# A two-layer recurrent attention and expert kernel: the order of the calls on all four engines is changed

## The diff under test

The calls in the head, the iteration and the tail of the four engines' lists are put in another order; on GpSimd the tail stays as it was. Each call keeps its operations, buffers and waits, so only the place of a wait in its engine's list differs. On TensorE the m_down calls start after m_up 4, where they started after m_up 8, and a_sT goes from before l_expert 5 to behind l_attT. On ScalarE the m_high calls are spread among the m_silu calls. On VectorE the m_scale calls come closer together, and what feeds the comb tiles (a_tot, a_den) and the statistics of layer 1 (l_aggr) comes earlier. On GpSimd m_low 0 goes ahead of a_rstd, a_comb ahead of l_sum 1 and l_rstd ahead of l_sum 2. The iterations, and the end of VectorE's tail (heads and the other tails are left out):

```diff
--- before
+++ after
@@ TensorE: iteration @@
             def iteration(i):
                 m_up(i, 0)
                 m_up(i, 1)
                 m_bcast(i, 1)
+                l_qkv(i - 1, 0)
                 m_up(i, 2)
                 l_hid(i - 1)
-                l_qkv(i - 1, 0)
+                m_up(i, 3)
                 m_bcast(i, 2)
-                m_up(i, 3)
                 m_up(i, 4)
+                m_down(i, 0)
+                m_up(i, 5)
+                m_bcast(i, 3)
+                m_up(i, 6)
                 l_logits(i - 1)
-                m_up(i, 5)
-                m_up(i, 6)
-                m_bcast(i, 3)
+                m_bcast(i, 4)
+                m_up(i, 7)
+                m_down(i, 1)
+                m_bcast(i, 5)
                 a_xT(i + 1)
-                m_up(i, 7)
                 m_up(i, 8)
-                m_down(i, 0)
                 l_qkv(i - 1, 1)
-                m_bcast(i, 4)
-                m_down(i, 1)
+                m_bcast(i, 6)
+                m_down(i, 2)
                 l_qkv(i - 1, 2)
                 l_expert(i - 1, 0)
-                m_bcast(i, 5)
+                m_bcast(i, 7)
                 a_prj(i + 1)
-                m_down(i, 2)
+                m_down(i, 3)
+                m_bcast(i, 8)
+                m_down(i, 4)
+                a_kvg(i + 1)
                 l_qkv(i - 1, 3)
-                m_bcast(i, 6)
-                m_down(i, 3)
-                a_kvg(i + 1)
-                m_bcast(i, 7)
                 l_expert(i - 1, 1)
-                m_down(i, 4)
-                m_bcast(i, 8)
-                a_wei(i + 1)
                 m_down(i, 5)
                 l_expert(i - 1, 2)
+                l_expert(i - 1, 3)
                 m_down(i, 6)
                 a_state(i + 1)
                 m_down(i, 7)
+                a_wei(i + 1)
                 m_down(i, 8)
-                l_expert(i - 1, 3)
+                l_expert(i - 1, 4)
                 a_out(i + 1)
-                l_expert(i - 1, 4)
                 m_pT(i)
+                l_ctx(i - 1)
                 l_qT(i - 1)
-                l_ctx(i - 1)
-                a_sT(i + 1)
                 l_expert(i - 1, 5)
+                l_expert(i - 1, 6)
                 l_nd(i - 1)
                 a_comb(i + 1)
-                l_expert(i - 1, 6)
                 l_expert(i - 1, 7)
                 l_attT(i - 1)
+                a_sT(i + 1)
                 l_proj(i - 1)
                 l_xT(i)
 
...
@@ ScalarE: iteration @@
             def iteration(i):
                 m_silu(i, 0)
+                m_high(i, 0)
                 m_silu(i, 1)
-                m_high(i, 0)
                 m_silu(i, 2)
+                l_v(i - 1, 0)
+                m_silu(i, 3)
+                m_silu(i, 4)
+                m_high(i, 1)
+                m_high(i, 2)
                 l_relu(i - 1)
-                m_high(i, 1)
-                m_silu(i, 3)
-                l_v(i - 1, 0)
-                m_silu(i, 4)
                 m_silu(i, 5)
+                m_high(i, 3)
                 m_silu(i, 6)
                 m_silu(i, 7)
+                m_high(i, 4)
+                a_xh(i + 1)
+                l_v(i - 1, 1)
                 m_silu(i, 8)
-                a_xh(i + 1)
-                m_high(i, 2)
-                l_v(i - 1, 1)
+                m_high(i, 5)
                 l_exp(i - 1, 0)
-                m_high(i, 3)
                 l_v(i - 1, 2)
+                a_prj(i + 1)
                 l_exp(i - 1, 1)
-                m_high(i, 4)
-                a_prj(i + 1)
+                m_high(i, 6)
                 l_v(i - 1, 3)
+                m_high(i, 7)
                 l_exp(i - 1, 2)
-                m_high(i, 5)
-                m_high(i, 6)
-                m_high(i, 7)
                 l_exp(i - 1, 3)
+                a_exp(i + 1)
                 m_high(i, 8)
                 a_state(i + 1)
-                a_exp(i + 1)
...
@@ VectorE: iteration @@
             def iteration(i):
+                a_stats(i + 1)
                 m_scale(i, 1)
-                a_stats(i + 1)
                 a_aggr(i + 1)
                 m_scale(i, 2)
                 a_norm(i + 1)
+                m_scale(i, 3)
                 l_top8(i - 1)
-                l_max(i - 1, 0)
-                m_scale(i, 3)
+                m_scale(i, 4)
                 l_topi(i - 1)
                 l_mask(i - 1)
+                l_max(i - 1, 0)
+                m_scale(i, 5)
                 l_subtract(i - 1, 0)
                 l_max(i - 1, 1)
-                m_scale(i, 4)
                 a_xl(i + 1)
+                m_scale(i, 6)
+                m_scale(i, 7)
+                l_prod(i - 1, 0)
                 l_subtract(i - 1, 1)
                 l_max(i - 1, 2)
-                m_scale(i, 5)
-                l_prod(i - 1, 0)
+                m_scale(i, 8)
+                a_kvg(i + 1)
                 l_subtract(i - 1, 2)
-                m_scale(i, 6)
+                a_top8(i + 1)
                 l_max(i - 1, 3)
-                m_scale(i, 7)
-                a_kvg(i + 1)
-                a_top8(i + 1)
+                l_prod(i - 1, 1)
                 l_subtract(i - 1, 3)
-                m_scale(i, 8)
-                l_prod(i - 1, 1)
-                l_total(i - 1)
-                a_wm(i + 1)
-                l_recip(i - 1)
                 a_topi(i + 1)
                 l_prod(i - 1, 2)
-                l_softmax(i - 1)
+                l_total(i - 1)
                 a_onehot(i + 1)
                 l_prod(i - 1, 3)
+                a_tot(i + 1)
+                l_recip(i - 1)
+                a_wm(i + 1)
+                a_den(i + 1)
+                l_softmax(i - 1)
                 m_pT(i)
+                l_prod(i - 1, 4)
+                m_x1(i)
                 a_ohs(i + 1)
-                a_tot(i + 1)
-                l_prod(i - 1, 4)
-                a_den(i + 1)
-                m_x1(i)
+                l_stats(i)
                 l_ctx(i - 1)
-                l_stats(i)
+                l_aggr(i)
                 l_prod(i - 1, 5)
+                l_prod(i - 1, 6)
                 l_dinv(i - 1)
                 l_attm(i - 1)
-                l_aggr(i)
-                l_prod(i - 1, 6)
                 l_prod(i - 1, 7)
...
@@ VectorE: tail, from its last l_xl on @@
                 l_attT(B - 2)
-                l_norm(B - 1)
                 l_xl(B - 1)
                 l_sg(B - 2)
+                l_max(B - 1, 0)
+                l_subtract(B - 1, 0)
                 l_top8(B - 1)
-                l_max(B - 1, 0)
                 l_topi(B - 1)
                 l_mask(B - 1)
-                l_subtract(B - 1, 0)
+                l_prod(B - 1, 0)
+                l_prod(B - 1, 1)
                 l_max(B - 1, 1)
                 l_subtract(B - 1, 1)
-                l_prod(B - 1, 0)
+                l_prod(B - 1, 2)
                 l_max(B - 1, 2)
-                l_prod(B - 1, 1)
                 l_subtract(B - 1, 2)
                 l_max(B - 1, 3)
-                l_prod(B - 1, 2)
                 l_subtract(B - 1, 3)
                 l_prod(B - 1, 3)
                 l_total(B - 1)
+                l_recip(B - 1)
                 l_prod(B - 1, 4)
-                l_recip(B - 1)
                 l_softmax(B - 1)
...
@@ GpSimd: iteration @@
             def iteration(i):
+                m_low(i, 0)
                 a_rstd(i + 1)
-                m_low(i, 0)
                 m_low(i, 1)
                 m_low(i, 2)
                 m_low(i, 3)
                 m_low(i, 4)
                 m_low(i, 5)
                 m_low(i, 6)
+                a_lsh(i + 1)
                 m_low(i, 7)
-                a_lsh(i + 1)
+                a_e12(i + 1)
                 m_low(i, 8)
                 l_sum(i - 1, 0)
-                a_e12(i + 1)
-                l_sum(i - 1, 1)
                 a_w12(i + 1)
                 a_comb(i + 1)
+                l_sum(i - 1, 1)
+                l_rstd(i)
                 l_sum(i - 1, 2)
-                l_rstd(i)
                 l_sum(i - 1, 3)
```

More of the change, by code:

```diff
@@ L525, in head @@
                 m_up(0, 0)
+                m_up(0, 1)
+                a_wei(0)
                 a_kvg(0)
-                a_wei(0)
-                m_up(0, 1)
                 a_state(0)
+                m_up(0, 2)
                 a_out(0)
-                m_up(0, 2)
-                a_sT(0)
                 m_up(0, 3)
                 m_up(0, 4)
+                a_sT(0)
                 a_comb(0)
                 m_up(0, 5)
+                m_up(0, 6)
                 m_bcast(0, 1)
-                m_up(0, 6)
                 m_up(0, 7)
+                m_up(0, 8)
                 m_bcast(0, 2)
-                m_up(0, 8)
+                m_down(0, 0)
                 a_xT(1)
                 m_bcast(0, 3)
-                m_down(0, 0)
+                m_down(0, 1)
                 m_bcast(0, 4)
-                m_down(0, 1)
                 a_prj(1)
@@ L549, in head @@
```

(165 more changed lines are left out.)

## The program it belongs to

```python
xn = _layernorm(x)
# layer 0: causal attention without a softmax, head size 8, tiled 16 times; proj
q, k, v = split(xn @ qkv_w.T + qkv_b)
s = tile(where(tril, q @ k.T, 0) @ v, 16) @ proj_w.T + proj_b
# layer 0: a shared expert and 8 experts of 128 x 128, weighted by a top-2 softmax of a gate
shared = silu(xn @ sh_up_w + sh_up_b) @ sh_down_w + sh_down_b
ye = silu(xn @ up_w[e] + up_b[e]) @ down_w[e] + down_b[e]
x = x + s * silu(sum_e(comb[e] * ye) + shared)
xn = _layernorm(x)
# layer 1: linear attention, q and k each through a softmax over 8 columns, 16 heads
out = (q @ (k.T @ v)) / (q . sum(k)) + q
s = out @ Wp.T + bp
# layer 1: one expert of 8, chosen by a two-layer router
sel = argmax(relu(xn @ W1 + b1) @ W2 + b2)
x = x + s * silu(xn @ expert_W[sel] + expert_b[sel])
```

## Baseline

| what | value |
|---|---|
| median of three executions | 346.82 us (344.58 to 349.81) |
| the profiled execution: time, span | 346.4 us, 344.6 us |
| PE busy | 298.7 us (87%) |
| PEld busy | 231.3 us (67%) |
| VectorE busy | 252.5 us (73%) |
| GpSimd busy | 233.1 us (68%) |
| ScalarE busy | 193.9 us (56%) |
| share of the chain that ended last: GpSimd, issue, PE, ScalarE, VectorE | 44%, 26%, 11%, 8%, 7% |

### Its profile

The page is one execution under the profiler, slowest core; times in us unless marked ns, Lnnn a source line. Parts: engine busy times, 40 slices in busy tenths (PEclk is TensorE's granted clock), DMA queues, the critical chain, the costliest instruction groups (busy, mean ns, idle before and its releaser), DMA issues.

```text
span 344.6 us, 5591 instructions
## 1 busy us (share of the span) xinstructions
PE 298.7 (87%) x1576; PEld 231.3 (67%) x1576; DVE 252.5 (73%) x806; ACT 193.9 (56%) x343; POOL 233.1 (68%) x291
## 2 busy tenths in 40 slices
PE   1679899998899979997899979997999889967872
PEld 0446648877687758876787758875787668756641
DVE  3666387799668977798669966897769946982682
ACT  2598638952586427942796347841894267602320
POOL 5538624498658975698648965798549866892194
PEclk9999999999999999999999999999999999995799
DMA  7900000000100001000100001000100010000011
GB/s 212 313 11 0 2 2 2 1 0 2 30 2 2 1 0 34 0 0 2 31 1 2 2 1 30 1 3 0 32 1 1 2 30 0 2 2 0 2 30 30
DMA packets 7284, 7.06 MB, mean 20 GB/s; under 512 B 812, under 2 KB 5828, under 8 KB 7254
## 3 DMA queue, kind: packets, MB, share of 16 engines
q1 hardware_dynamic: 7254, 6.71, 6.5%
HBM read 4.61 MB, written 2.10 MB: 19 GB/s over the span
## 4 chain that ended last, share of the span: by engine, by line
POOL 44%; issue 26%; PE 11%; ACT 8%; DVE 7%; DMA 2%; POOLq 1%; SPq 1%; DVEq 0%; ACTq 0%
POOL act_l L1528 19%; POOL sum L1536 9%; PE bank L298 9%; POOL sum L1541 8%; DVE xn L999 3%; ACT act_s L756 3%; POOL rs L1481 2%; POOL sel L1546 2%; DMA sel<-sels 2%; PE bank L308 2%; DVE st L983 2%; ACT L726 1%; POOL ve L1477 1%; DVE mv L988 1%; POOL ohw L1507 1%
## 5 line engine op out<-in xcount | busy, mean ns | idle before, releaser
L1528 POOL TENSOR_TENSOR act_l<-act_c,act_h 128x512 fp32r<-128x512 f32 x64 | 81.7, 1293 | 39.7 <-ACT act_h L703 39.7
L756 ACT ACTIVATE act_s<-bank,vec 128x512 f32<-128x512 f32 x72 | 48.7, 687 | 13.8 <-PE bank L298 13.6
L1098 DVE TENSOR_TENSOR act_c<-act_s,bank 128x512 f32<-128x512 f32 x64 | 43.7, 683 | 15.2 <-PE bank L298 7.8
L1536 POOL TENSOR_TENSOR sum<-prod 128x512 f32<-128x512 f32 x32 | 40.9, 1278 | 13.6 <-DVE prod L1233 13.6
L703 ACT ACTIVATE act_h<-act_c 128x512 fp32r<-128x512 f32 x64 | 39.1, 623 | 11.5 <-PE bank L298 9.8
L1233 DVE TENSOR_TENSOR prod<-bank,mask 128x512 f32<-128x512 f32 x64 | 43.4, 681 | 0.8 <-PE bank L298 0.3
L1541 POOL TENSOR_TENSOR sum<-sum 128x256 f32<-128x256 f32 x32 | 31.3, 977 | 2.5
L298 PE MATMUL bank<-xh,wup_h 128*128 128x512 f32 x72 | 31.6, 439 | 1.5 <-ACT act_s L756 1.4
L298 PE MATMUL bank<-act_h,wdn_h 128*128 128x512 f32 x72 | 30.3, 421 | 1.6 <-POOL act_l L1528 1.6
L298 PE MATMUL bank<-xl,wup_h 128*128 128x512 f32 x72 | 28.6, 398 | 0.0
L298 PE MATMUL bank<-xh,wup_l 128*128 128x512 f32 x72 | 28.6, 397 | 0.0
(11 more groups left out here) (175 smaller groups left out, 753.1 us busy)
## 6 DMA issues: line engine op xcount, KB each, us to landing
out<-xs SPq DMA_DIRECT2D x8, 256.0 KB, 2.3
wup<-w_up SPq DMA_DIRECT2D x1, 576.0 KB, 3.7
wdn<-w_dn SPq DMA_DIRECT2D x1, 576.0 KB
wex<-w_ex SPq DMA_DIRECT2D x1, 512.0 KB
cst<-consts SPq DMA_DIRECT2D x1, 281.5 KB, 2.9
xs<-x SPq DMA_DIRECT2D x1, 256.0 KB, 2.9
wqkv<-w_qkv SPq DMA_DIRECT2D x1, 192.0 KB
wpj<-w_pj SPq DMA_DIRECT2D x1, 64.0 KB, 2.7
```

Of the source, the lines that this page charges most:

```text
L756: nc.scalar.activation(act_s[k][:, :], UP[k % 2][:, :], ACT.Silu, bias=vec[:, V_UP + e:V_UP + e + 1]).then_inc(s_silu, 1)
L1098: v.tensor_tensor(act_c[k % NC][:, :], act_s[k][:, :], CB[:, :], ALU.mult).then_inc(s_scaled, 1)
L1528: g.tensor_tensor(act_l[k % NR][:, :], src[:, :], act_h[k % NR][:, :].bitcast(F32), ALU.subtract).then_inc(s_act_l, 1)
L1536: g.tensor_tensor(sum4[b][:, :, :], prod[b][:, 0], prod[b][:, 1], ALU.add).then_inc(s_sum4, 1)
```

## On the chip

Run time went down by 3.5%.

The changed kernel takes 334.1 us (median of 332.87 to 338.1) where the kernel before takes 348.3 us (344.58 to 350.08): the ratio is 0.9645, with an interval of 0.9568 to 0.9722. The medians hold a few executions that were over 1.5% slower than the fastest of their kernel, and the ratio leaves these out: without them it is 345.7 us before and 333.4 us after in the mean, 12.3 us or 3.6% faster. The forecast was 333.5 us.

The account below looks back on a forecast made before the run. The six equal passes were taken to bound the kernel, TensorE busy 35.18 of 37.80 us each. Turns (12.6 us) and tail (about 1 us), together 13.5 us from 346.8, gave 333.5 us, range 325 to 343 us.

Parts of the forecast that it names:

- seven shorter turns of the pass: Six passes and the turn into the tail: about 1.8 us less each, 7 x 1.8 = 12.6 us.
- 1 us in the tail: Tail: the first two products of the last chunk, for which GpSimd waits 13.6 us, come earlier; about 1 us.
- 0.67 us (comb tiles): Turn of the pass: GpSimd makes comb tiles before its second sum, VectorE feeds them earlier; TensorE's 0.67 us wait goes.
- 0.4 us (a_sT moved into the wait for attT): Turn of the pass: a_sT, one matmul, fills about 0.4 of TensorE's 0.94 us wait for attT.
- 0.77 us (xn1, through l_rstd): Turn of the pass: l_rstd ahead of the third sum, statistics ahead of three products; TensorE's 0.77 us wait goes.
- m_low no longer held behind a_rstd: Earlier in the pass: GpSimd no longer holds m_low behind a_rstd's wait for statistics, reaching its sums sooner; no separate size.
- act_l's 42.4 us of waiting for act_h: GpSimd, earlier in the pass: m_high comes early enough to take most of act_l's starved time, 42.4 us in all.
- The stall feared for the middle of the pass: Mid-pass: earlier m_down, m_high, and relu stall in-order lists, 1 us net in seven passes, 354 us; slower by over 2%: 0.06.

## Afterwards

### Why the total came out right, and the sum behind it did not

The kernel went from 345.7 to 333.4 us in the mean, ratio 0.9645 (0.9568 to 0.9722). The forecast was 333.5 us: 12.6 us from seven shorter turns of the pass and 1 us in the tail. (These are 13.6 us, and from 346.8 us that gives 333.2; the forecast took 13.5 and wrote 333.5.) The direction and the size of the whole held. The steps did not.

**The main cause: shorter passes, and beside them a shorter head and tail, in about equal parts.** A steady pass fell from 37.78 to 36.76 us, 0.53 us of it ahead of the last m_low and 0.49 us behind, as shown below. With only the six iterations in the new order the kernel took 341.4 us, ratio 0.9855; with only the heads and tails in it, 341.0 us, ratio 0.9857, both beside 345.8 us for the kernel before. Cut at the first and the seventh transposition of xn1 on TensorE, the spans of one execution each read:

| us | start to the first | six passes | rest | span |
|---|---|---|---|---|
| kernel before | 51.07 | 226.60 | 66.93 | 344.6 |
| only the iterations new | 51.60 | 221.90 | 69.10 | 342.6 |
| only the heads and tails new | 47.70 | 227.90 | 64.80 | 340.4 |
| changed kernel | 49.86 | 221.01 | 65.43 | 336.3 |
| changed kernel, with an early addition on GpSimd that costs nothing | 47.99 | 220.07 | 62.84 | 330.9 |

From the first row to the last it is 3.1 + 6.5 + 4.1 = 13.7 us, where 12.6 us for the turns and 1 us for the tail were forecast. The close total is luck: the passes gave half of their term, and parts that the forecast left out or made small gave the rest.

**The step that failed: the idle time of TensorE was added up as if each wait lay alone on the path.** The forecast took 0.67 us (comb tiles), 0.4 us (a_sT moved into the wait for attT) and 0.77 us (xn1, through l_rstd) off each pass, 1.84 us. A pass fell by 1.02 us, from 37.78 to 36.76. Put back alone, a_sT made the pass 0.09 us longer and not 0.4; l_rstd made it 0.41 us longer and not 0.77.

Where the 1.02 us came from shows when a pass is cut on ScalarE and GpSimd at its first silu, at the start of its last m_low and at the end of its last sum. Some lines of such a pass before the change (start, duration, instruction, idle before):

```profile
128.39 1.26 ACT L756 ACTIVATE act_s<-bank,vec 128x512 f32<-128x512 f32 x2
139.10 1.30 POOL L1528 TENSOR_TENSOR act_l<-act_c,act_h 128x512 fp32r<-128x512 f32 x1 [3.40 <-ACT act_h L703]
149.00 1.28 POOL L1528 TENSOR_TENSOR act_l<-act_c,act_h 128x512 fp32r<-128x512 f32 x1
164.99 0.46 POOL L1546 TENSOR_TENSOR sel<-sum 128x128 f32<-128x128 f32 x1
166.15 1.26 ACT L756 ACTIVATE act_s<-bank,vec 128x512 f32<-128x512 f32 x2
```

The means of five passes:

| us | first silu to last m_low | last m_low to end of last sum | to the next first silu | pass |
|---|---|---|---|---|
| kernel before | 20.61 | 16.48 | 0.69 | 37.78 |
| changed kernel | 20.08 | 16.11 | 0.57 | 36.76 |
| changed kernel, an addition ahead of the last sum | 20.08 | 16.65 | 0.57 | 37.31 |
| changed kernel, l_rstd put back | 20.25 | 16.23 | 0.69 | 37.17 |

Over half of the gain, 0.53 us, lies ahead of the last m_low. The forecast named that part (m_low no longer held behind a_rstd, m_high earlier, so that GpSimd reaches its sums sooner) and gave it no time of its own. From the last m_low to the next first silu, where all of the 1.84 us was to come, 0.49 us came.

The reason shows on ScalarE at the turn of a pass, before the change:

```profile
165.04 0.69 ACT L703 ACTIVATE xh<-bank,vec 128x512 fp32r<-128x512 f32 x1 [5.05 <-PE bank L308]
165.63 0.62 ACT L809 ACTIVATE g<-sel 128x512 f32<-128x512 f32 x1
```

The first silu of the next pass stands behind the gate, and the gate needs two things: ScalarE free of l_xh, which hangs on l_rstd, xn1 and TensorE's transposition, and GpSimd's last sum, which ended at 165.45 us. The two paths ended within 0.2 us of each other. TensorE showed only one of them as its wait. Taking 0.77 us from that one lets the other decide. After the change it does:

```profile
161.24 0.69 ACT L703 ACTIVATE xh<-bank,vec 128x512 fp32r<-128x512 f32 x1 [1.28 <-PE bank L308]
162.38 0.63 ACT L809 ACTIVATE g<-sel 128x512 f32<-128x512 f32 x1 [0.44 <-POOL sel L1546]
162.91 0.67 ACT L756 ACTIVATE act_s<-bank,vec 128x512 f32<-128x512 f32 x1
```

ScalarE is done with l_xh at 161.9 us and waits 0.44 us for GpSimd's last sum. So GpSimd's work from its last m_low on, with no idle time of more than 0.2 us from 146.23 to 162.34 us, now sets the second part of the pass. An addition of 0.61 us put ahead of its last sum made the pass 0.55 us longer, while TensorE waited 1.8 us in all in that same turn; the same addition in GpSimd's idle time early in the pass cost nothing (36.74 us).

The first part of the pass is read from the chain that ended last, and no run tested it. Before, it ran from the silus over the statistics and a_rstd to the m_low calls on GpSimd, with a wait of 3.40 us ahead of m_low 2 (the second line above) for m_high 2, which ScalarE did behind m_silu 8. After, it runs from the first silu over TensorE, which works there without a break, and VectorE to the last m_high and the last m_low:

```profile
126.16 0.68 ACT act_s L756
126.88 8.71 PE bank L298 x40
135.59 0.44 PE bank L308 x4
136.03 6.09 PE bank L298 x27
142.13 0.59 PE bank L308 x4
142.74 0.46 DVE kvg L1037
...
144.64 0.43 DVE qk L1147
...
145.63 0.53 ACT act_h L703
146.23 1.28 POOL act_l L1528
```

Part of TensorE's freed time turned into a new wait, 0.60 us for att. VectorE, which makes att, lists no wait from 143.1 us to the end of its work on xn1, and its new list has l_prod 6 ahead of l_dinv and l_attm; that this order causes the wait was not tested.

**GpSimd's starved time did not fall, and the total was the wrong thing to watch.** The forecast wanted most of act_l's 42.4 us of waiting for act_h gone. It became 47.7 us, in 39 pieces instead of 27, while GpSimd's wait for the statistics (in a_rstd and l_rstd) fell from 17.3 to 5.4 us. What counted is when the last m_low starts, 0.53 us sooner in each pass. In the changed kernel an addition of 0.61 us in the idle time ahead of m_low 5 cost nothing: there GpSimd's idle time is slack.

**The stall feared for the middle of the pass did not come.** The way to 354 us was a TensorE that waits in the middle of the pass, behind relu or an early m_down. In the pass read above TensorE's timeline lists no wait from 126.88 us, right behind the turn, to the wait for att at 157.88 us.

**The tail was sized at 1 us and gave about 4, of which some 1.5 us look like the order.** The first products of the last chunk come earlier, as was said, and GpSimd's wait for them fell from 13.6 to 8.7 us. In the tail TensorE also waits less for the last xn1. Before:

```profile
311.37 1.12 PE L308 MATMUL bank<-cst,xn 128*128 128x128 f32 x4 [3.55 <-DVE xn L999]
```

With heads and tails in the new order alone:

```profile
308.36 1.10 PE L308 MATMUL bank<-cst,xn 128*128 128x128 f32 x4 [1.55 <-DVE xn L999]
```

Part of the tail's time is TensorE's clock. Two stretches of the tail before (length, then busy time of PE, PEld, DVE, ACT and POOL with counts, granted clock, DMA share, GB/s):

```profile
310.00:312.00 2.00, 0.63 (x3) 0.63 (x4) 1.28 (x5) 0.00 (x0) 1.85 (x2) 0.50 0.00 0
312.00:314.00 2.00, 2.00 (x11) 1.90 (x10) 0.69 (x1) 1.21 (x2) 0.46 (x1) 0.50 0.00 0
```

The granted clock is 0.50 there, the lower of the two levels (1.2 of 2.4 GHz). It fell at about 309.3 us, within the 3.55 us in which TensorE did nothing, and stays low until about 323 us. From 276 us on it is low for 14.2 us in all in this profile. The changed kernel's own profile has as much of it, 14.2 us, in other places, and there the rest of the span is 65.43 us against 66.93: 1.5 us, which is an estimate of what the order gives. In the six profiles with the new tail that rest grows with the time at the low clock, from 62.8 us at 4.0 us of it to 65.4 us at 14.2. So the other 2.6 of the 4.1 us go with the clock. The mean granted clock is 0.974 to 0.979 in seven executions of the kernel before and 0.973 to 0.993 in five of the changed one; that the new order causes the difference is likely, but not shown.

**The head was left out.** It gave up to 3 us. From the first projection on TensorE to the first transposition of xn1 the kernel before took 51.07 - 12.41 = 38.66 us and the kernel with only the heads and tails new 47.70 - 10.69 = 37.01 us, 1.65 us less. Over all profiles it is 37.0 to 38.3 us in six with the new head and 38.7 and 39.3 us in two with the old one, so the order gives something here, and how much varies. The other 1.7 us lies ahead of that, where no call of the change stands; that projection began at 10.7 to 11.8 us with the new head and at 12.3 and 12.4 us with the old one, and the cause of that stays open. One wait in the old head shows what the order could save there:

```profile
41.49 0.47 PE L298 MATMUL bank<-act_h,wdn_h 128*128 128x512 f32 x1 [1.37 <-POOL act_l L1528]
```

With the new order the last m_down calls of the head find act_l ready.

### What to carry to other kernels

Where several engines meet at one instruction, write down for each of its inputs when it was ready, before you price a wait: here two paths ended 0.2 us apart, and the wait that TensorE showed was the visible one of two. Idle time of the busiest engine is an upper bound, not a sum to be claimed: of 1.84 us at the turn 0.49 came. The gain of an earlier call ends where the second path ends. Ask of a starved engine when its last piece of work starts, not how long it waits in all. To find which engine's late work decides, add a small operation to it late and early in the pass: 0.61 us cost 0.55 us late and nothing early. And price the head and the tail of a pipelined kernel by themselves: here the new order in them alone gave 4.8 us and in the six passes alone 4.4.

### What the runs showed of the hardware

A tiny GpSimd operation became long beside a VectorE multiplication of two tiles in SBUF. In the changed kernel the product w12, of 8 elements in each partition, took 1.18 us on GpSimd:

```profile
150.07 1.18 POOL L1503 TENSOR_TENSOR w<-esh,rden 128x8 f32<-128x8 f32 x1
```

VectorE ran the softmax's multiplication at that time:

```profile
149.89 1.30 DVE L1163 TENSOR_TENSOR qk<-qk,qk_rs 128x1024 f32<-128x1024 f32 x1
```

It ended at 151.19 us and w12 at 151.25 us. In the kernel before, where w12 came at another time, it took 0.20 us, and an addition of 128x256 that met the same multiplication took 1.88 us instead of 0.73:

```profile
151.54 1.22 DVE L1163 TENSOR_TENSOR qk<-qk,qk_rs 128x1024 f32<-128x1024 f32 x1
151.60 1.88 POOL L1541 TENSOR_TENSOR sum<-sum 128x256 f32<-128x256 f32 x1
```

The multiplication ended at 152.76 us, and the addition 0.72 us later, as long as it takes alone. The Trainium skill, "SBUF — State Buffer", section "Who interferes with whom", says that a VectorE instruction with two inputs in SBUF contends with GpSimd instructions that read SBUF; the trace agrees, at some 1 us in each pass. It falls on GpSimd's unbroken work, which sets the second part of the pass. The new order moved that loss from one operation to another and did not take it away.
